# Experts' results stored indirectly to their tokens' rows, and read back with plain transfers

## The chip, the cores and the metric

One Trainium2 chip, of which the kernel uses one core. The metric is device time in microseconds (us) of one launch, measured over several runs. Beside them stands one execution under the hardware profiler. It has a span (first to last instruction) and a time of its own.

## The reference

A Mamba block with residual and layer norm, then a mixture of experts with residual and layer norm. The change touches only the second part, on 4096 tokens of 512 float32 numbers:

```python
scores = jax.nn.sigmoid(xt @ gate_w.T)                    # 4096 x 8
top_scores, top_idx = jax.lax.top_k(scores, 2)
top_scores = top_scores / (sum(top_scores) + 1e-20) * 2.5
h = einsum('td,edh->eth', xt, w1);  u = einsum('td,edh->eth', xt, w3)
y = einsum('eth,ehd->etd', silu(h) * u, w2)               # h has 352 columns
routed = einsum('etd,te->td', y, combine)                 # two experts a token
shared = silu(xt @ sw1) * (xt @ sw3) @ sw2
out = layernorm(x + routed + shared)
```

## The kernel before

`mamba` runs first and leaves the tokens in the DRAM tensor `x1`, and for most of them `x1` plus the shared expert's result in `out`. `moe` then runs in stages, each engine with its own instruction list and semaphores written by hand.

1. **Routing.** The two experts of every token are found; VectorE computes for each of the 8192 (token, choice) pairs a slot `dest` in a list sorted by expert. Each expert's part of the list is padded to whole tiles of 128, so the list has `MOE_TILES` = 71 tiles, 9088 slots.
2. **The list.** `tiles_of` (VectorE) makes one-hot matrices, `list_tokens` (TensorE, L1326) multiplies them. The sum is the token number of each slot, and 0 where a slot is padding. L1562 copies it into `got`. This runs beside the last four tiles of the shared expert (`KEPT`).
3. **The experts' loop**, 71 tiles. GpSimd gathers a tile's 128 token rows from `x1` with an indirect DMA (L1213) into a ring of four; TensorE transposes them, multiplies with `w13` (L1302) and `w2` (L1316); ScalarE copies the result into one of two `y` buffers (L1422) and issues the store of the tile to `y_rows` (L1424), rows in list order.
4. **The last stage**, `NT` = 32 tiles of 128 tokens. For each, GpSimd issues two gathers from `y_rows` by `dest` (L1229), one for each choice, into `y_pair`, a ring of four; SP loads the tile of `out` into the ring `xg`, for tiles 12 and up (tiles 0 to 11 are loaded during the experts, `early_rows`); VectorE adds both, weighted (L1583, twice), and takes row statistics (L1586). After every four tiles it makes the variance (L1594 to L1601), GpSimd takes the power -0.5 (`root`, L1223), VectorE the shift (L1607, placed behind the next tile's sum), and ScalarE scales the four tiles (L1437) and issues their stores (L1439) out of `y_end`, a ring of eight.

GpSimd's list in the last stage is: eight gathers, one `root`, eight gathers, and so on. In the profile `y_pair` and `y_end` have the name `w`, since they lie in the memory of the expert weights `w13`.

Of the kernel before, what the change touches and what calls it, by code (L numbers as in the profile page):

```python
# [5 lines left out]
F32 = mybir.dt.float32  # L6
# [5 lines left out]
P = 128  # L12
# [96 lines left out]
MOE_TILES = TOPK * NTOK // P + E - 1  # L109
LIST_ROWS = MOE_TILES * P  # L110

# [896 lines left out]
def moe(nc, t, counters):  # L1008
# [3 lines left out]
    with ctx:  # L1012
        def sb(name, shape, dt=F32):
            return ctx.enter_context(nc.sbuf_tensor(name, shape, dt))
# [4 lines left out]
        def sems(name, n=RING):  # L1019
            return [sem(f"{name}{i}") for i in range(n)]  # L1020
# [38 lines left out]
        share = sb("share", [P, TOPK, NT])  # L1059
        token = sb("token", [P, NT], U32)  # L1060

# [13 lines left out]
        row = sb("row", [P, P])  # L1075
        token_f = sb("token_f", [P, NT])
        list_row_i = sb("list_row_i", [P, TOPK, NT], U32)
        list_tile_i = sb("list_tile_i", [P, TOPK, NT], U32)
        list_row = sb("list_row", [P, TOPK, NT])
        list_tile = sb("list_tile", [P, TOPK, NT])  # L1080
# [26 lines left out]

        gathered, x_loaded = sems("gathered"), sems("x_in")
        x_turned, x_copied, upped, h_made, g_made, g_turned, g_copied, downed = (
# [15 lines left out]
        def _(sp):  # L1125
# [36 lines left out]
            for q in range(EARLY):  # L1162
                sp.dma_start(early_rows[q], t["out"][q * P:(q + 1) * P, :]).then_inc(early_loaded, 16)
            for q in range(EARLY, NT):
                i = q % RING
                if q < EARLY + RING:
                    sp.wait_ge(x_turned, KEPT + max(range(i, MOE_TILES, RING)) + 1)
                else:
                    sp.wait_ge(added, TOPK * (q - RING) + 1)
                sp.dma_start(xg[:, i], t["out"][q * P:(q + 1) * P, :]).then_inc(x_loaded[i], 16)  # L1170

        @block.gpsimd
        def _(pool):
# [23 lines left out]
            then(pool.iota(slot_i[:], pattern=[[1, MOE_TILES]], base=0, channel_multiplier=0))  # L1197
            then(pool.iota(token[:], pattern=[[P, NT]], base=0, channel_multiplier=1))
            then(pool.iota(row_i[:], pattern=[[1, P]], base=0, channel_multiplier=0))
            assert steps == CONSTANTS  # L1200


            pool.wait_ge(dest_made, 1)
            pool.wait_ge(list_made, 1)
            for q in range(MOE_TILES):
# [5 lines left out]
                else:  # L1211
                    pool.wait_ge(r_turned, KEPT - RING + i + 1)
                pool.indirect_dma_start(xg[:, i], None, t["x1"],  # L1213
                                        bass.IndirectOffsetOnAxis(ap=got[:, q:q + 1], axis=0)).then_inc(gathered[i], 16)

            for n in range(2):
                pool.wait_ge(y_stored[n], 16 * ((MOE_TILES + 1 - n) // 2))

# [5 lines left out]

            for q in range(NT):
                if q >= RING:
                    pool.wait_ge(added, TOPK * (q - RING + 1))
                for c in range(TOPK):
                    pool.indirect_dma_start(y_pair[:, q % RING, c], None, t["y_rows"],  # L1229
                                            bass.IndirectOffsetOnAxis(ap=dest[:, c, q:q + 1], axis=0)).then_inc(gathered[q % RING], 16)  # L1230
                if q >= END_TILES and q % END_TILES == END_TILES - 1:
                    root(q // END_TILES - 1)
            root(NT // END_TILES - 1)
# [127 lines left out]
        def _(act):  # L1361
# [52 lines left out]
            def give_y(q):  # L1414
                n = q % 2
                act.wait_ge(downed, KEPT + q + 1)

                if q < 2:
                    act.wait_ge(kept_stored[n], 16 * KEPT // 2)
                else:  # L1420
                    act.wait_ge(y_stored[n], 16 * (q // 2))
                act.activation(y[:, n], y_ps[:], ACT.Copy).then_inc(y_made, 1)  # L1422
                act.wait_ge(y_made, KEPT + q + 1)
                act.dma_start(t["y_rows"][q * P:(q + 1) * P, :], y[:, n]).then_inc(y_stored[n], 16)  # L1424

# [18 lines left out]
        def _(dve):  # L1444
# [12 lines left out]
            then(dve.tensor_copy(row[:], row_i[:]))  # L1457
            then(dve.tensor_copy(token_f[:], token[:]))
            dve.wait_ge(logits_scored, 1)
# [47 lines left out]
            def tiles_of(m):  # L1507
# [4 lines left out]
                if m >= 2:  # L1512
# [6 lines left out]
                dve.wait_ge(tile_hot_step, m + 1)  # L1519
                dve.tensor_tensor(hot_tile, hot_tile, token_f[:, own].unsqueeze(1).unsqueeze(3).to_broadcast(each),  # L1520
                                  ALU.mult).then_inc(tile_hot_made, 1)
# [31 lines left out]
            for g in range(KEPT):  # L1553
                for m in range(LIST_PACE * g, min(LIST_PACE * (g + 1), LIST_PARTS)):
                    tiles_of(m)
                gate_u(g, g == 0)
                if g > 0:
                    add_kept(g - 1)
                copy_g(g, g == 0)
                if LIST_PACE * g < LIST_PARTS <= LIST_PACE * (g + 1):  # L1560
                    dve.wait_ge(listed, LIST_PARTS)
                    dve.tensor_copy(got[:], list_ps[:, 0:MOE_TILES]).then_inc(list_made, 1)  # L1562
            owners()
# [6 lines left out]
            def add_up(q):  # L1570

                n = q % END_RING
                i = q % RING
                dve.wait_ge(gathered[i], 16 * (len(range(i, MOE_TILES, RING)) + TOPK * (q // RING + 1)))
                if q >= END_RING:
# [96 lines left out]
```

## Time and profile before

| | |
|---|---|
| median of 3 runs | 2963.81 us (2962.18 to 2964.71) |
| profiled execution, its own time | 2964.35 us |
| its span | 2962.6 us |
| stage of the experts (about) | 2270 to 2851 us of the span |
| last stage | 2851 to 2962.6 us |
| PE / DVE / ACT / POOL busy over the span | 82% / 68% / 58% / 67% |

PE is TensorE, DVE is VectorE, ACT is ScalarE, POOL is GpSimd; SPq, ACTq and POOLq are the queues in which these engines issue DMAs. The busy shares are means over stages that have nothing in common, so the stages are read one by one below. The DMA share is that of 16 engines.

### The profile page before, as it was taken

To read this page: it belongs to the slowest core of one execution; us is meant where nothing else is said; L and a number is where in the kernel's file an instruction comes from. 1 tells how busy PE (TensorE), PEld (TensorE's weight loads), DVE (VectorE), ACT (ScalarE), POOL (GpSimd) and SP (SyncE) were. 2 spreads that over 40 slices of the span, in tenths; PEclk is the share of its full clock that TensorE was granted. 3 is DMA by queue.
4 is the path that set the end of the run, shared out by engine and by line. 5 is a ranking of instruction groups with operands and counts; after the bars stand their busy time and mean duration, and the time that the engine had idled before them with its cause. 6 is when DMAs were issued, how large, how long until landed. Compare 5 with 4: busy or idle time off the path is not lost. (4 is left out here: it accounts for less than half of the span.)

```text
span 2962.6 us, 31042 instructions
## 1 busy us (share of the span) xinstructions
PE 2414.7 (82%) x9769; PEld 1454.1 (49%) x9769; DVE 2024.2 (68%) x2349; ACT 1720.3 (58%) x2702; POOL 1990.3 (67%) x750
## 2 busy tenths in 40 slices
PE   7668778987887898788789778877867999999940
PEld 2344554554454455445445544544545566665520
DVE  2688988988888898888889888898852111111137
ACT  4767787787778678677867777777410121112112
POOL 0988997988889789888978888899601111111136
PEclk9789889998999999899899989988869999999975
DMA  3545554556455544555554554455346222211148
GB/s 121 161 150 161 179 175 152 164 168 191 145 173 174 169 158 163 184 158 171 167 176 154 168 177 167 156 160 184 113 162 239 65 67 68 64 64 65 64 135 298
DMA packets 188606, 446.48 MB, mean 151 GB/s; under 512 B 21784, under 2 KB 21912, under 8 KB 187160
## 3 DMA queue, kind: packets, MB, share of 16 engines
q1 hardware_dynamic: 158208, 373.70, 38.9%
q0 software_dynamic: 10800, 35.40, 3.9%
q10 hardware_dynamic: 19440, 35.40, 3.1%
q8 instruction: 84, 1.38, 0.2%
q14 instruction: 74, 0.61, 0.1%
HBM read 400.00 MB, written 44.42 MB: 150 GB/s over the span
## 5 line engine op out<-in xcount | busy, mean ns | idle before, releaser
L965 DVE TENSOR_TENSOR_SCAN v<-ps,v 128x512 f32<-128x512 f32 x1024 | 1200.1, 1206 | 118.6 <-ACT ps L663 99.8
L463 POOL TENSOR_TENSOR v<-du,b_bc 128x2048 f32<-128x2048 f32 x256 | 1160.9, 4539 | 149.8 <-PE ps L850 129.6
L663 ACT ACTIVATE ps<-delta,a_neg 128x512 f32<-128x512 f32 x1024 | 691.0, 690 | 295.5 <-DVE v L965 294.5
L803 PE MATMUL ps<-xn_t,w_in 128*128 128x512 f32 x1024 | 533.7, 671 | 151.2 <-DVE u L925 95.6
L850 PE MATMUL ps<-ident,v 128*128 128x128 f32 x4096 | 555.9, 285 | 85.0 <-POOL v L471 83.0
L850 PEld LDWEIGHTS ps<-ident,v 128*128 128x128 f32 x4096 | 499.2, 148 | 236.4 <-issue 136.8
L1213 POOL DMA_INDIRECT xg<-x_dram,got x71 | 67.5, 951 | 567.1 <-PE moe_ps L1293 476.4
L973 DVE TENSOR_TENSOR v<-v,ps 128x1024 f32<-128x1024 f32 x352 | 420.9, 1196 | 40.2 <-ACT ps L671 40.1
L471 POOL TENSOR_TENSOR v<-v,c_bc 128x1024 f32<-128x1024 f32 x160 | 377.7, 2361 | 59.9 <-DVE v L965 59.7
L803 PEld LDWEIGHTS ps<-xn_t,w_in 128*128 128x128 f32 x1024 | 211.2, 217 | 402.6 <-issue 241.0
L1302 PE MATMUL moe_ps<-w,xt 128*128 (+1 forms) x1200 | 373.9, 465 | 1.8 <-ACT xt L1391 1.5
L1302 PEld LDWEIGHTS moe_ps<-w,xt 128*128 128x128 f32 x1200 | 225.4, 193 | 117.2 <-issue 6.5
L1535 DVE TENSOR_TENSOR gated<-moe_ps,act_h 128x352 f32<-128x352 f32 x75 | 39.3, 525 | 348.2 <-ACT act_h L1397 348.2
L671 ACT ACTIVATE ps<-c_bc 128x512 f32<-128x512 f32 x352 | 211.1, 600 | 94.7 <-DVE v L973 86.3
L839 PE MATMUL ps<-w_out,sres 128*128 128x512 f32 x512 | 235.7, 605 | 18.5 <-DVE acc L949 17.7
L1397 ACT ACTIVATE act_h<-moe_ps 128x352 f32<-128x352 f32 x75 | 34.8, 464 | 348.5 <-PE moe_ps L1302 348.5
L925 DVE SCALAR_TENSOR_TENSOR u<-ps,conv_w,u 128x511 f32<-128x511 f32 (+2 forms) x192 | 143.7, 748 | 119.7 <-ACT u L592 115.1
L1316 PE MATMUL moe_ps<-w,gt 128*128 (+3 forms) x450 | 205.9, 593 | 1.8 <-DVE gt L1544 1.8
L822 PE MATMUL ps<-x_in,w_f 128*128 128x512 f32 x336 | 153.9, 601 | 3.4 <-ACT sres L615 2.5
L839 PEld LDWEIGHTS ps<-w_out,sres 128*128 128x128 f32 x512 | 94.7, 195 | 117.1 <-issue 96.3
L1543 DVE COPY gt<-moe_ps 128x256 f32<-128x256 f32 x75 | 31.8, 424 | 168.1 <-PE moe_ps L1308 168.1
L1422 ACT ACTIVATE y<-moe_ps 128x512 f32<-128x512 f32 x71 | 42.4, 597 | 142.2 <-PE moe_ps L1316 142.2
(176 smaller groups left out, 2489.7 us busy)
## 6 DMA issues: line engine op xcount, KB each, us to landing
b_bc<-bc_rows_dram SPq DMA_DIRECT2D x256, 512.0 KB, 4.5
c_bc<-bc_rows_dram SPq DMA_DIRECT2D x512, 256.0 KB, 3.9
w_in<-w_in_dram SPq DMA_DIRECT2D x128, 256.0 KB, 2.9
y_rows_dram<-y ACTq DMA_DIRECT2D x71, 256.0 KB, 2.0
w<-w_dram SPq DMA_DIRECT2D x9, 1408.0 KB, 12.7
w_f<-w_f_dram SPq DMA_DIRECT2D x42, 256.0 KB, 6.3
x_in<-x_dram SPq DMA_DIRECT2D x8, 1024.0 KB, 7.6
acc<-x_dram SPq DMA_DIRECT2D x8, 1024.0 KB, 8.0
```

Of the source, the lines that this page charges most:

```text
L463: pool.tensor_tensor(v[:, k % RING_V], du[:, GW * g:GW * (g + 1)].unsqueeze(2).to_broadcast(each), b_bc[:, k % RING_BC].unsqueeze(1).to_br ...
L471: pool.tensor_tensor(h, h, c_bc[:, k % RING_BC, 1].unsqueeze(1).to_broadcast([P, GW, L]), ALU.mult).then_inc(odd_weighed, 1)
L663: act.activation(da_ps[s % RING_DA][:], delta[:, blk], ACT.Exp, scale=a_neg[:, blk, state:state + 1]).then_inc(da_made, 1)
L671: act.activation(c_ps[:], c_bc[:, k % RING_BC, n], ACT.Copy).then_inc(c_copied, 1)
L803: last = pe.matmul(bank[:], w_in[:, n % W_RING, c], xn_t[:, c, :], start=c == 0, stop=c == KC - 1)
L822: last = pe.matmul(bank[:], w_f[:, n % F_RING, c], x1_t[:, c], start=c == 0, stop=c == KC - 1)
L839: last = pe.matmul(bank[:], sres[:, g * GB + j, tt * P:(tt + 1) * P], w_out[:, g * GB + j], start=j == 0, stop=j == GB - 1)
L850: return pe.matmul(y_ps[tt // 2][:, (tt % 2 * GW + j) * P:(tt % 2 * GW + j + 1) * P], src[:, tt * P:(tt + 1) * P], ident[:], is_transpose= ...
L965: dve.tensor_tensor_scan(h, da_ps[s % RING_DA][:], h, 0.0, ALU.mult, ALU.add).then_inc(scanned, 1)
L973: dve.tensor_tensor(h, h, c_ps[:].unsqueeze(1).to_broadcast([P, GW, L]), ALU.mult).then_inc(weighed, 1)
L1302: last_mm = pe.matmul(out[:, 0:HID], xt[:, 0, c], w13[:, e, c, lo:lo + HID], start=c == 0, stop=c == KC - 1)
L1316: last_mm = pe.matmul(y_ps[:], gt[0:hi - lo, n], w2[0:hi - lo, e, n], start=n == 0, stop=n == len(HC) - 1)
```

## The change

The list that TensorE makes now sums `goal` = 2 (token + 1) + choice in place of the token. The result, `put`, is a row of a DRAM tensor `y_rows` of 2 x 4097 rows: the results of a token lie side by side, its first choice's and then its second's. A padded slot has `put` = 0, a row that nobody reads. `got`, the token to gather, is now worked out from `put` with four more VectorE instructions. GpSimd stores a tile's result with an indirect DMA by `put`, in the experts' loop, six gathers later than the tile's own; ScalarE no longer issues a store there. Each store waits for the one before it. In the last stage GpSimd has the eight `root`s only, and SP loads both results of 128 tokens with one plain transfer of 512 KB.

```diff
@@ constants and tiles
-LIST_ROWS = MOE_TILES * P
+PUT_LAG = 6
-        token = sb("token", [P, NT], U32)
+        put = sb("put", [P, MOE_TILES], U32)
-        token_f = sb("token_f", [P, NT])
+        goal = sb("goal", [P, TOPK, NT])
+        goal_i, token_i, token_f = list_row_i, slot_i, owner
@@ SP, last stage
-            for q in range(EARLY, NT):
+            for q in range(EARLY, EARLY + RING):
                 i = q % RING
-                if q < EARLY + RING:
-                    sp.wait_ge(x_turned, KEPT + max(range(i, MOE_TILES, RING)) + 1)
-                else:
-                    sp.wait_ge(added, TOPK * (q - RING) + 1)
+                sp.wait_ge(x_turned, KEPT + max(range(i, MOE_TILES, RING)) + 1)
                 sp.dma_start(xg[:, i], t["out"][q * P:(q + 1) * P, :]).then_inc(x_loaded[i], 16)
+            for n in range(2):
+                sp.wait_ge(y_stored[n], 16 * ((MOE_TILES + 1 - n) // 2))
+            for q in range(NT):
+                i, at = q % RING, TOPK * (P * q + 1)
+                if q >= RING:
+                    sp.wait_ge(added, TOPK * (q - RING + 1))
+                sp.dma_start(y_pair[:, i], t["y_rows"][at:at + TOPK * P, :].rearrange("(p c) d -> p c d", c=TOPK)).then_inc(pair_loaded[i], 16)
+                if q >= EARLY + RING:
+                    sp.dma_start(xg[:, i], t["out"][q * P:(q + 1) * P, :]).then_inc(x_loaded[i], 16)
@@ GpSimd
-            then(pool.iota(token[:], pattern=[[P, NT]], base=0, channel_multiplier=1))
+            then(pool.iota(goal_i[:], pattern=[[1, TOPK], [TOPK * P, NT]], base=TOPK, channel_multiplier=TOPK))
-            pool.wait_ge(dest_made, 1)
+            def put_y(q):
+                pool.wait_ge(y_made, KEPT + q + 1)
+                if q > 0:
+                    pool.wait_ge(y_stored[(q - 1) % 2], 16 * ((q + 1) // 2))
+                pool.indirect_dma_start(t["y_rows"], bass.IndirectOffsetOnAxis(ap=put[:, q:q + 1], axis=0),
+                                        y[:, q % 2], None).then_inc(y_stored[q % 2], 16)
@@ in the loop over the 71 tiles, behind the gather
-            for n in range(2):
-                pool.wait_ge(y_stored[n], 16 * ((MOE_TILES + 1 - n) // 2))
+                if q >= PUT_LAG:
+                    put_y(q - PUT_LAG)
+            for q in range(MOE_TILES - PUT_LAG, MOE_TILES):
+                put_y(q)
@@ last stage
-            for q in range(NT):
-                if q >= RING:
-                    pool.wait_ge(added, TOPK * (q - RING + 1))
-                for c in range(TOPK):
-                    pool.indirect_dma_start(y_pair[:, q % RING, c], None, t["y_rows"],
-                                            bass.IndirectOffsetOnAxis(ap=dest[:, c, q:q + 1], axis=0)).then_inc(gathered[q % RING], 16)
-                if q >= END_TILES and q % END_TILES == END_TILES - 1:
-                    root(q // END_TILES - 1)
+            for n in range(NT // END_TILES - 1):
+                root(n)
@@ ScalarE, give_y
-                act.wait_ge(y_made, KEPT + q + 1)
-                act.dma_start(t["y_rows"][q * P:(q + 1) * P, :], y[:, n]).then_inc(y_stored[n], 16)
@@ VectorE
-                dve.tensor_tensor(hot_tile, hot_tile, token_f[:, own].unsqueeze(1).unsqueeze(3).to_broadcast(each),
+                dve.tensor_tensor(hot_tile, hot_tile, goal[:, :, own].unsqueeze(3).to_broadcast(each),
-                    dve.tensor_copy(got[:], list_ps[:, 0:MOE_TILES]).then_inc(list_made, 1)
+                    then(dve.tensor_copy(put[:], list_ps[:, 0:MOE_TILES]))
+                    then(dve.tensor_scalar(token_i[:], put[:], TOPK // 2, None, ALU.logical_shift_right))
+                    then(dve.tensor_copy(token_f[:], token_i[:]))
+                    then(dve.tensor_scalar(token_f[:], token_f[:], -1.0, 0.0, ALU.add, ALU.max))
+                    dve.tensor_copy(got[:], token_f[:]).then_inc(list_made, 1)
-                dve.wait_ge(gathered[i], 16 * (len(range(i, MOE_TILES, RING)) + TOPK * (q // RING + 1)))
+                dve.wait_ge(pair_loaded[i], 16 * (q // RING + 1))
```

GpSimd's list before, at the end of the experts' loop and in the last stage (`w` is `y_pair`, read from list order by `dest`):

```order
L1229 DMA w<-y_rows_dram,dest 128x512
L1223 TENSOR_TENSOR rstd<-var,minus_halves 128x4 [waits row_vared]
L1229 DMA w<-y_rows_dram,dest 128x512 [waits added]
L1229 DMA w<-y_rows_dram,dest 128x512
L1229 DMA w<-y_rows_dram,dest 128x512 [waits added]
L1229 DMA w<-y_rows_dram,dest 128x512
L1229 DMA w<-y_rows_dram,dest 128x512 [waits added]
L1229 DMA w<-y_rows_dram,dest 128x512
L1229 DMA w<-y_rows_dram,dest 128x512 [waits added]
L1229 DMA w<-y_rows_dram,dest 128x512
L1223 TENSOR_TENSOR rstd<-var,minus_halves 128x4 [waits row_vared] x2
```

So before, each `root` stood behind the eight gathers of a later group.

GpSimd's list now, from the last gather of the experts' loop to its end (L1217 is the indirect store, L1229 the gather of token rows, L1240 the `root`):

```order
L1217 DMA y_rows_dram<-y,put 8194x512 [waits y_stored0,y_made]
L1229 DMA xg<-x_dram,got 128x512 [waits x_turned]
L1217 DMA y_rows_dram<-y,put 8194x512 [waits y_stored1,y_made]
L1217 DMA y_rows_dram<-y,put 8194x512 [waits y_stored0,y_made]
L1217 DMA y_rows_dram<-y,put 8194x512 [waits y_stored1,y_made]
L1217 DMA y_rows_dram<-y,put 8194x512 [waits y_stored0,y_made]
L1217 DMA y_rows_dram<-y,put 8194x512 [waits y_stored1,y_made]
L1217 DMA y_rows_dram<-y,put 8194x512 [waits y_stored0,y_made]
L1217 DMA y_rows_dram<-y,put 8194x512 [waits y_stored1,y_made]
L1240 TENSOR_TENSOR rstd<-var,minus_halves 128x4 [waits row_vared] x8
```

The gathers that stood between the `root`s are gone; a store stands behind each gather of token rows, and six stores behind the last one.

SP's queue at the start of the last stage, before:

```order
L1170 DMA xg<-out_dram 128x512 [waits x_turned] x4
L1170 DMA xg<-out_dram 128x512 [waits added] x16
```

Before, SP had the tiles of `out` alone. SP's queue at the same place now (`w` is `y_pair`):

```order
L1169 DMA xg<-out_dram 128x512 [waits x_turned] x4
L1177 DMA w<-y_rows_dram 128x1024 [waits y_stored1,y_stored0]
L1177 DMA w<-y_rows_dram 128x1024 x3
L1177 DMA w<-y_rows_dram 128x1024 [waits added] x13
L1179 DMA xg<-out_dram 128x512
L1177 DMA w<-y_rows_dram 128x1024 [waits added]
L1179 DMA xg<-out_dram 128x512
```

The loads of both results now stand in SP's queue, the first behind the last store of the experts, and from tile 16 on each is followed by the load of the tile of `out`.

## Rows read from the trace of the kernel before

**Rows 1.** Busy time of each engine by stretch (us), clock, DMA share, GB/s.
```profile
core 0: us, PE busy (x) PEld busy (x) DVE busy (x) ACT busy (x) POOL busy (x), PEclk, DMA share, GB/s
2400.00:2800.00 400.00, 400.00 (x1436) 239.82 (x1435) 57.15 (x150) 81.20 (x150) 47.35 (x50) 1.00 0.20 66
...
2900.00:2930.00 30.00, 0.00 (x0) 0.00 (x0) 24.65 (x46) 9.01 (x12) 23.35 (x23) 0.50 0.94 330
```
**Rows 2.** Timeline where the experts end and the last stage begins: start, length, instruction.
```profile
2830.95 0.60 ACT L1422 ACTIVATE y<-moe_ps 128x512 f32<-128x512 f32 x1 [1.98 <-PE moe_ps L1316]
...
2839.04 0.60 ACT L1422 ACTIVATE y<-moe_ps 128x512 f32<-128x512 f32 x1 [1.98 <-PE moe_ps L1316]
...
2846.68 0.60 ACT L1422 ACTIVATE y<-moe_ps 128x512 f32<-128x512 f32 x1 [2.11 <-PE moe_ps L1316]
...
2850.64 0.60 ACT L1422 ACTIVATE y<-moe_ps 128x512 f32<-128x512 f32 x1 [3.37 <-PE moe_ps L1316]
2851.27 0.33 ACTq L1424 DMA_DIRECT2D y_rows_dram<-y  x1
2853.54 0.95 POOL L1229 DMA_INDIRECT w<-y_rows_dram,dest  x1 [48.23 <-DMA y_rows_dram<-y]
2854.80 0.95 POOL L1229 DMA_INDIRECT w<-y_rows_dram,dest  x1 [0.30 <-issue]
...
2858.37 1.54 DVE L1583 SCALAR_TENSOR_TENSOR w<-w,share 128x512 f32<-128x512 f32 x2 [10.74 <-DMA w<-y_rows_dram,dest]
```
**Rows 3.** Timeline of one group of four tiles in the last stage.
```profile
2934.94 0.16 DVE L1607 SCALAR_TENSOR_TENSOR shift<-pair,rstd 128x4 f32<-128x4 f32 x1 [1.20 <-POOL rstd L1223]
2935.05 0.77 DVE L1583 SCALAR_TENSOR_TENSOR w<-w,share,xg 128x512 f32<-128x512 f32 x1
...
2942.59 0.75 DVE L1583 SCALAR_TENSOR_TENSOR w<-w,share,xg 128x512 f32<-128x512 f32 x1
...
2944.17 0.69 DVE L1586 BATCH_NORM_STATS2 row_stats<-w 128x6 f32<-128x512 f32 x1
2944.57 0.95 POOL L1229 DMA_INDIRECT w<-y_rows_dram,dest  x1 [0.30 <-issue]
2945.55 1.05 POOL L1223 TENSOR_TENSOR rstd<-var,minus_halves 128x4 f32<-128x4 f32 x1
2946.63 0.16 DVE L1607 SCALAR_TENSOR_TENSOR shift<-pair,rstd 128x4 f32<-128x4 f32 x1 [1.77 <-POOL rstd L1223]
```
**Rows 4.** Timeline, the end of the last group.
```profile
2954.04 0.17 DVE L1601 TENSOR_SCALAR var<-var 128x4 f32<-128x4 f32 x1
...
2960.06 0.34 ACTq L1439 DMA_DIRECT2D out_dram<-w  x1
```
**Rows 5.** DMA queues in the stretch 2853 to 2963 us: packets, MB, share.
```profile
q0 software_dynamic: 5120, 16.78, 47.8%
q10 hardware_dynamic: 4608, 8.39, 20.0%
q1 hardware_dynamic: 2304, 4.20, 10.5%
```
**Rows 6.** Five of the stretches of 5 us, columns as in rows 1.
```profile
2905.00:2910.00 5.00, 0.00 (x0) 0.00 (x0) 3.65 (x10) 0.00 (x0) 4.07 (x5) 0.50 1.04 411
...
2915.00:2920.00 5.00, 0.00 (x0) 0.00 (x0) 4.72 (x12) 0.44 (x1) 3.78 (x5) 0.50 1.03 387
2920.00:2925.00 5.00, 0.00 (x0) 0.00 (x0) 2.48 (x5) 1.35 (x2) 4.17 (x5) 0.50 1.00 366
...
2930.00:2935.00 5.00, 0.00 (x0) 0.00 (x0) 2.79 (x8) 0.00 (x0) 4.10 (x4) 0.50 1.04 413
...
2940.00:2945.00 5.00, 0.00 (x0) 0.00 (x0) 4.53 (x11) 0.00 (x0) 3.78 (x5) 0.50 1.02 395
```
**Rows 7.** Issue to landing: L1424; L1213 from 2300 to 2500, then 2792 to 2800; L1229.
```profile
DMA to landing us min/median/max: 2.0/2.0/2.9
...
DMA to landing us min/median/max: 3.2/3.3/3.8
...
DMA to landing us min/median/max: 4.1/4.1/4.1
...
DMA to landing us min/median/max: 3.4/5.1/7.3
```
**Rows 8.** DMA issues of the program (KB each, median to landing); L329's own landing times.
```profile
b_bc<-bc_rows_dram SPq DMA_DIRECT2D x256, 512.0 KB, 4.5
...
DMA to landing us min/median/max: 3.3/4.5/7.3
```
**Rows 9.** Timeline where the list is copied.
```profile
2247.39 0.22 DVE L1562 CAST got<-moe_ps 128x71 uint32<-128x71 f32 x1
...
2251.82 0.52 DVE L1535 TENSOR_TENSOR gated<-moe_ps,act_h 128x352 f32<-128x352 f32 x1 [4.21 <-ACT act_h L1397]
```
**Rows 10.** Waits from 2850 us on: total, times, longest.
```profile
DVE shift L1607 <- POOL rstd L1223: 15.8, 8, 3.7
...
DVE w L1583 <- DMA w<-y_rows_dram,dest: 13.0, 5, 10.7
```
**Rows 11.** Issue to landing from 2920 to 2935 us: L1170's loads, then L1439's stores.
```profile
DMA to landing us min/median/max: 6.1/6.9/7.6
...
DMA to landing us min/median/max: 6.5/8.1/9.7
```
**Rows 12.** A stretch of 5 us while the experts' weights load, columns as in rows 1.
```profile
2245.00:2250.00 5.00, 5.00 (x19) 3.00 (x18) 1.35 (x4) 0.00 (x0) 0.00 (x0) 1.00 1.05 444
```

More of the change, by code:

```diff
@@ L1106, in moe @@
             sem(n) for n in ("early_loaded", "tile_hot_step", "tile_hot_made", "listed", "list_made"))
-        gathered, x_loaded = sems("gathered"), sems("x_in")
+        gathered, x_loaded, pair_loaded = sems("gathered"), sems("x_in"), sems("pair_loaded")
         x_turned, x_copied, upped, h_made, g_made, g_turned, g_copied, downed = (
@@ L1457, in _ @@
             then(dve.tensor_copy(row[:], row_i[:]))
-            then(dve.tensor_copy(token_f[:], token[:]))
+            then(dve.tensor_copy(goal[:], goal_i[:]))
             dve.wait_ge(logits_scored, 1)
@@ L1664 @@
     t["x1"] = nc.dram_tensor("x1_dram", (NTOK, DM), F32, kind="Internal").ap()
-    t["y_rows"] = nc.dram_tensor("y_rows_dram", (LIST_ROWS, DM), F32, kind="Internal").ap()
+    t["y_rows"] = nc.dram_tensor("y_rows_dram", (TOPK * (NTOK + 1), DM), F32, kind="Internal").ap()
     t["out"] = nc.dram_tensor("out_dram", (NTOK, DM), F32, kind="ExternalOutput").ap()
```

## The prediction

> **What bounds the kernel now.** I read the stretches first, then the timeline at the two ends of the last stage, then its waits and its DMA queues. In the experts' loop TensorE is busy 400.00 of 400 us at full clock, while GpSimd has 47.35 us and the DMA engines a fifth [rows 1]. A tile takes 8.09 us there (from one copy of `y` at 2830.95 to the next at 2839.04) [rows 2], so nothing that the change adds on GpSimd, VectorE or the DMA engines counts unless it grows to about a tile's length. In the last stage TensorE is idle and GpSimd (23.35 of 30 us), VectorE (24.65) and the DMA engines (0.94) are all nearly full [rows 1].
>
> The timeline says which sets the pace. Two consecutive shifts lie 11.69 us apart, which is one group of four tiles [rows 3]. In that time GpSimd issues eight gathers, each 0.95 us with 0.30 us between them, so 10.0 us, and one root of 1.05 us; with the gap around the root that is 11.3 us or more. VectorE asks for the shift when its variance is long made, and waits 1.77 us, because the root stands behind the gathers in GpSimd's list [rows 3]. Over the stage these waits are 15.8 us in 8 times; gathered data alone costs VectorE 13.0 us, of which 10.7 are the start [rows 10]. So GpSimd's list is the bound, VectorE and the DMA engines stand close behind it.
>
> **The change, part by part.**
>
> *Experts' loop.* GpSimd gets one indirect store a tile: by the gather's row 1.25 us, so it is busy 2.5 us of 8.08. The gathers behind it in GpSimd's list are issued when a slot of the ring of four comes free, three tiles before their data is used, 24 us, against a landing of 3.3 us [rows 7]. The new wait of a store for the one before it (8 us earlier) holds only if a store lands later than about 7.8 us. ScalarE loses 71 issues of 0.33 us; TensorE does not wait for it, so nothing. All of it: 0. The cover is the busy TensorE; if it went, 2.5 us a tile is what there is to pay.
>
> *The list.* Four more VectorE instructions on 128x71, 0.22 us each by the copy that stands there [rows 9], about 1.0 us with their waits. VectorE is idle 4.21 us before its next product [rows 9], and the first gathers wait for the last kept tile, some 12 us later. The product with `goal` has the same 568 columns as that with the token. 0.
>
> *The seam.* Before: the last result is copied at 2851.24, its store lands at 2853.3, two gathers are issued, the first sum starts at 2858.37 [rows 2]. Now: an indirect store from 2851.35, then a load of 512 KB, then the first sum. The trace has no indirect store. From below: the plain store lands in 2.0 us, and an indirect issue is 0.6 us longer, so 2.6. From above: no gather of the last stage took more than 7.3 us, under load [rows 7]. In the quiet loop a gather lands in 3.3 us [rows 7]. The last tiles of the list are padding, all 128 rows of them the same row; the gathers between 2792 and 2800 us, which read one row 128 times, took 4.1 us [rows 7]. I take 4.0: landing at 2855.3. The load: 512 KB took 4.5 us in the median beside other traffic and 3.3 at least [rows 8]; here nothing else runs, so 3.5 from SP's issue, with 0.3 us of semaphores. First sum at 2859.1, 0.7 us later than before (between -1.2 and +5).
>
> *The last stage by VectorE.* With the gathers gone, GpSimd is free when the variance is made; root and its semaphores take 1.1 us, a tile's sum takes 2.2, so the shift waits for nothing. From the shift's end at 2935.05 to 2942.59 there are three tiles and the variance (7.54 us), from there the fourth tile to 2944.86 (2.27), and 0.11 for the shift: 9.92 us a group in place of 11.69 [rows 3]. Eight groups: 8 x 9.81 + 7 x 0.11 = 79.2 us from the first sum to the last variance. Before, this was 2954.21 - 2858.37 = 95.8 us [rows 2, 4]. So the last variance is at 2938.3. Behind it the same root, shift, four scalings and stores: 2962.6 - 2954.2 = 8.4 us [rows 4], end at 2946.7.
>
> *The last stage by DMA.* The bytes don't change: 16.78 + 8.39 + 4.20 = 29.4 MB [rows 5], that is 0.52 MB a tile of results, 0.26 stored, and 0.26 of `out` for the last 16 tiles. Tiles 0 to 15 move 0.79 MB each, 3.15 MB a group, 317 GB/s at 9.92 us: not a limit. Groups four to seven also load `out`: 4.19 MB a group. In the five stretches of 5 us where the share is 1.00 or more the rates are 411, 387, 366, 413 and 395, mean 394 GB/s [rows 6]; at that a group takes 10.6 us, 0.7 more than VectorE, 2.9 us over four groups. The loads run up to three tiles ahead, which pays for about a third: I take 2.0. Bounds: 0 at 444 GB/s, the weights' rate [rows 12]; and 7.0 if a group stays at today's 11.7.
>
> The gathers' own queue moved 16.78 MB in 47.8% of 110 us, 319 GB/s of occupied engine time, SP's queue 364 [rows 5]. So the plain loads should not be worse per byte.
>
> The Trainium skill speaks against this gain (HBM Reference, Specifications): the effective bandwidth of one core is about 358 GB/s. The rows with 411, 413 and 444 GB/s on one core show more than that [rows 6, 12]. By that rule the second half would stay at 4.19 MB / 358 = 11.7 us a group, which is the first rival below.
>
> *Sum.* 2946.7 + 2.0 = 2948.7 us of span, 13.9 less than 2962.6. The profiled execution's own time was 1.75 above its span; the median of the runs is 1.2 above that span, and I compare with the median: 2949.9, called 2950.
>
> **The rivals.**
>
> *The DMA engines hold the second half.* For it: the share of 0.94 at 330 GB/s already [rows 1], and stores that land only after 8.1 us in the median late in the stage [rows 11]; the ring of eight in `y_end` gives a store about 6.7 us before VectorE wants its buffer at the new pace. Against it: 394 GB/s in full stretches, and a third of the traffic leaves GpSimd's queue. Price: groups four to seven stay at 11.7 us, 7.0 us in place of the 2.0 in the sum: 2955.
>
> *The writes to the one padding row go one after another.* 9088 slots hold 8192 results, so 896 rows are written to row 0, and the last three tiles at least look like padding alone. Each store waits for the one before it. If 128 writes to one row take 0.1 us each, a store lands after 12.8 us. The results of tiles 68 to 70 are ready at 2839.7, 2847.3 and 2851.2 [rows 2], so the last lands at 2839.7 + 3 x 12.8 = 2878.1, 22.8 us later than I take, and the time is 2973: slower by 9. It decides against the change from a landing of 9.9 us (2839.7 + 3 x 9.9 = 2869.4, which is the 2855.3 of above and the whole gain of 14). Against it: 128 reads of one row cost 0.8 us more than spread ones [rows 7], and I know no reason in the rows for writes to cost 12 times that. The Trainium skill says of such a scatter (DMA: Bandwidth & Descriptors, Rules for kernel authors) that each duplicate's write goes out on its own; no row here shows what that costs.
>
> *Loads land too late.* Sum and load share a ring of four. At a landing of 6 us with 0.4 us of issue and 1.5 us of sums, the ring turns in 7.9 us, below four tiles (9.9). It would need 8 us. In a milder case (the indirect store at 6, the first load at 4.5, rate 366) the time is 2950 + 2 + 1 + 1.5 = 2954.5, inside the range. The loads of `out` landed after 6.9 us in the median late in the stage [rows 11], so this joins the first rival.
>
> *The change doesn't get its chance:* a cost in the experts' loop, such as gathers that come too late behind the stores. 0.2 us a tile would be 14 us, and the time 2964, no change. TensorE's data is loaded 24 us ahead, so little speaks for it.
>
> **How the numbers follow.** Forecast, 2946 to 2953: 0.60. DMA engines hold, or late loads, 2953 to 2958: 0.24. Row 0 serial, from 2958 up: 0.08, of which 0.06 slower and 0.02 no change. No gain by a cost in the loop: 0.08, of which 0.05 are no change and 0.01 slower, and 0.02 still a gain. A measurement of this kernel tells about 0.2% (6 us) from no change. So faster: 0.60 + 0.24 + 0.02 = 0.86, within 0.2% 0.07, slower 0.07. The range goes from 2945.5 (store at 2.6, load at 3.3, rate no limit: 2950 - 2.0 - 1.6, rounded down for what VectorE may gain beside an idle GpSimd) to 2957.5 (the first rival with a seam of 2 us more).
>
> **What would show it.** Right: no wait of the shift for the root but the last; shifts 9.9 to 10.0 us apart in the first four groups and about 10.5 in the last four; first sum at about 2859; the last copy of `y` still at 2851.2; the indirect stores land in 3 to 4 us, and in about 4 at the end. Wrong: the last `y` copied later (cost in the loop); a gap over 10 us before the first load (row 0); groups of 11 us and more with VectorE waiting for `y_rows` or for its own stores at a share near 1 (DMA).

## The result and the profile after

The changed kernel takes 2946.05 us (median of 4 runs, 2941.4 to 2947.09) where the kernel before takes 2963.36. The ratio is 0.9941, with a 95% interval of 0.9925 to 0.9957. That is 17.3 us less; 13.9 were forecast. The time lies in the range, 4 us below the forecast and close to the lower end of 2945.5. In two later sets of runs the changed kernel took 2945.28 and 2947.47 us, 18.9 and 18.7 less than the kernel before in the same sets.

Stretches of the changed kernel's last stage, of 5 us and one of 35 us: busy time of PE, PEld, DVE, ACT and POOL, then TensorE's granted clock, the DMA share and GB/s.

```profile
2870.00:2875.00 5.00, 0.00 (x0) 0.00 (x0) 4.83 (x7) 3.25 (x4) 0.00 (x0) 0.50 0.86 268
...
2885.00:2890.00 5.00, 0.00 (x0) 0.00 (x0) 4.72 (x13) 0.68 (x1) 1.48 (x1) 0.50 0.92 337
...
2900.00:2905.00 5.00, 0.00 (x0) 0.00 (x0) 4.83 (x8) 2.44 (x3) 0.00 (x0) 0.50 1.03 408
2905.00:2910.00 5.00, 0.00 (x0) 0.00 (x0) 4.49 (x12) 0.95 (x2) 1.48 (x1) 0.50 1.05 413
...
2915.00:2920.00 5.00, 0.00 (x0) 0.00 (x0) 4.29 (x11) 0.81 (x1) 1.48 (x1) 0.50 1.05 415
...
2895.00:2930.00 35.00, 0.00 (x0) 0.00 (x0) 32.19 (x66) 10.56 (x13) 5.91 (x4) 0.50 1.04 409
```

The reader is to see two things against [rows 1, 6]. GpSimd has one instruction in 10 us where it was the fullest list. VectorE is busy 4.7 to 4.8 of 5 us up to 2900 us. From 2900 to 2930 us it falls a little short of that in every second stretch, while the DMA engines move 408 to 415 GB/s without a break.

Who waits in the changed kernel from 2850 us on (waiter, releaser, us in total, times, longest):

```profile
POOL rstd L1240 <- DVE var L1614: 74.5, 8, 15.6
...
DVE w L1596 <- DMA w<-y_rows_dram: 11.7, 1, 11.7
...
POOL y_rows_dram L1217 <- DMA y_rows_dram<-y,put: 4.0, 1, 4.0
DVE w L1596 <- DMA xg<-out_dram: 1.2, 3, 0.5
DVE shift L1620 <- POOL rstd L1240: 1.1, 1, 1.1
```

GpSimd now waits for VectorE's variance. The shift waits once, at the very end, where it waited 8 times and 15.8 us in all [rows 10]. VectorE waits for data once at the start, and then three times, 1.2 us together, for the tile of `out`.

The timeline of the changed kernel at the seam (start, length, instruction):

```profile
2846.29 0.97 POOL L1217 DMA_INDIRECT y_rows_dram<-y,put  x1 [6.67 <-ACT y L1433]
...
2849.39 0.60 ACT L1433 ACTIVATE y<-moe_ps 128x512 f32<-128x512 f32 x1 [3.37 <-PE moe_ps L1327]
2851.27 0.97 POOL L1217 DMA_INDIRECT y_rows_dram<-y,put  x1 [4.00 <-DMA y_rows_dram<-y,put]
2854.45 5.53 SPq L1177 DMA_DIRECT2D w<-y_rows_dram  x5
2858.09 1.54 DVE L1596 SCALAR_TENSOR_TENSOR w<-w,share 128x512 f32<-128x512 f32 x2 [11.72 <-DMA w<-y_rows_dram]
```

In this execution the last store went 1.3 us after the end of the last copy of `y` (2849.99), since the store before it had landed late. In the second and third profile it goes 0.3 us after the copy, so the wait cost 1.0 us. The last store landed after 3.2 us, and the first load of 512 KB was there 3.6 us after SP issued it.

Two consecutive groups of the changed kernel early in the stage, and behind them the shifts of the next three groups:

```profile
2879.48 0.15 DVE L1620 SCALAR_TENSOR_TENSOR shift<-pair,rstd 128x4 f32<-128x4 f32 x1
...
2887.09 1.48 POOL L1240 TENSOR_TENSOR rstd<-var,minus_halves 128x4 f32<-128x4 f32 x1 [8.18 <-DVE var L1614]
...
2889.13 0.15 DVE L1620 SCALAR_TENSOR_TENSOR shift<-pair,rstd 128x4 f32<-128x4 f32 x1
...
2898.79 0.15 DVE L1620 SCALAR_TENSOR_TENSOR shift<-pair,rstd 128x4 f32<-128x4 f32 x1
...
2908.45 0.15 DVE L1620 SCALAR_TENSOR_TENSOR shift<-pair,rstd 128x4 f32<-128x4 f32 x1
...
2918.65 0.15 DVE L1620 SCALAR_TENSOR_TENSOR shift<-pair,rstd 128x4 f32<-128x4 f32 x1
...
2928.90 0.15 DVE L1620 SCALAR_TENSOR_TENSOR shift<-pair,rstd 128x4 f32<-128x4 f32 x1
```

The shifts are 9.65 us apart, where they were 11.69 [rows 3], and none of them has a wait behind its name. The last two steps shown are longer, 10.20 and 10.25 us; they lie in the stretch of 408 to 415 GB/s.

**Where the time went.** I cut each profile at five points: TensorE's first transposition of an expert tile, the end of the last copy of `y`, the first weighted sum, the end of the last variance, and the end of the span. The table holds every run below too; times in us.

| kernel | first expert tile at | loop | seam | last stage | tail | span | median |
|---|---|---|---|---|---|---|---|
| before | 2270.4 | 580.9 | 7.1 | 95.8 | 8.4 | 2962.6 | 2963.4 |
| changed | 2268.9 | 581.1 | 8.1 | 78.9 | 8.4 | 2945.3 | 2946.0 |
| changed, second time | 2270.6 | 581.0 | 7.2 | 79.2 | 8.4 | 2946.3 | 2945.3 |
| changed, third time | 2271.6 | 581.2 | 7.1 | 78.8 | 8.4 | 2947.1 | 2947.5 |
| gathers kept | 2269.4 | 581.0 | 8.9 | 94.9 | 9.5 | 2963.6 | 2965.4 |
| plain stores | 2269.3 | 581.0 | 5.7 | 78.5 | 8.4 | 2942.9 | 2945.3 |
| two loads a tile | 2267.6 | 581.2 | 7.2 | 80.1 | 8.4 | 2944.4 | 2947.0 |
| root moved (of before) | 2267.9 | 581.3 | 7.1 | 98.9 | 8.8 | 2964.0 | 2967.3 |
| spare rows | 2267.2 | 581.1 | 6.5 | 79.4 | 8.4 | 2942.6 | 2944.9 |
| split tail | 2271.8 | 581.3 | 7.0 | 78.5 | 7.2 | 2945.8 | 2947.7 |
| all to row 0 | 2268.8 | 580.9 | 7.2 | 79.1 | 8.4 | 2944.3 | 2946.2 |
| fewer statistics | 2269.1 | 581.3 | 7.3 | 77.0 | 8.4 | 2943.1 | 2944.8 |
| three small things | 2272.4 | 580.9 | 6.9 | 78.8 | 7.2 | 2946.2 | 2947.7 |

The column of the first expert tile lies ahead of nearly all that these kernels change, and it moves between 2267.2 and 2272.4. So a difference of 2 us in the totals says little; the columns behind it say more. In the pair of before and changed the difference of 17.3 us is 1.5 ahead of the change, -0.2 in the loop, -1.0 at the seam, 17.0 in the last stage, and nothing in the tail.

### The profile page after: what moved, and what is told of

Same layout as the page of the kernel before. It is cut to its first block and busy times, and to the rows that moved or that the text cites. A ratio compares the mean times of both kernels' runs of the same rounds, so it can differ in the third digit from the quotient of the medians.

```text
span 2945.3 us, 31083 instructions
## 1 busy us (share of the span) xinstructions
PE 2414.1 (82%) x9769; PEld 1454.0 (49%) x9769; DVE 2024.6 (69%) x2353; ACT 1719.8 (58%) x2702; POOL 1997.7 (68%) x757
## 5 line engine op out<-in xcount | busy, mean ns | idle before, releaser
L1229 POOL DMA_INDIRECT xg<-x_dram,got x71 | 68.9, 970 | 357.0 <-PE moe_ps L1304 262.6
L1217 POOL DMA_INDIRECT y_rows_dram<-y,put x71 | 70.1, 987 | 186.7 <-ACT y L1433 179.0
```

## Experiments

**1. Keep the gathers.** Is it that GpSimd no longer issues them, or that the data now lies side by side?

```diff
@@ SP, last stage
-                sp.dma_start(y_pair[:, i], t["y_rows"][at:at + TOPK * P, :].rearrange("(p c) d -> p c d", c=TOPK)).then_inc(pair_loaded[i], 16)
@@ GpSimd, last stage: as before, but from the new rows
+            for q in range(NT):
+                if q >= RING:
+                    pool.wait_ge(added, TOPK * (q - RING + 1))
+                for c in range(TOPK):
+                    pool.indirect_dma_start(y_pair[:, q % RING, c], None, t["y_rows"],
+                                            bass.IndirectOffsetOnAxis(ap=goal_at[:, c, q:q + 1], axis=0)).then_inc(gathered[q % RING], 16)
+                if q >= END_TILES and q % END_TILES == END_TILES - 1:
+                    root(q // END_TILES - 1)
```

> The changed kernel, but its last stage reads the new rows with 64 gathers on GpSimd, as the kernel before did (one more constant table, and one row of y_rows filled once). Theory (GpSimd's list of 8 gathers and a root set the pace of the last stage): the shifts are 11.7 us apart again and nearly the whole gain is gone, 2962 to 2966 us. Rival (the results lay scattered in memory and are now read from neighbouring rows, and that is what made it faster): groups near 10 us, 2947 to 2952.

It took 2965.41 us, ratio 1.0006 (0.9996 to 1.0015): no gain at all. The last stage takes 94.9 us, and its shifts are 11.5 to 11.9 us apart. Its waits from 2850 us on:

```profile
POOL w L1253 <- issue: 16.1, 55, 0.3
...
DVE shift L1633 <- POOL rstd L1247: 13.9, 8, 3.1
...
POOL w L1253 <- DVE w L1609: 2.4, 8, 0.3
```

The same waits in the kernel before, for the gathers alone (L1229):

```profile
POOL w L1229 <- issue: 15.5, 53, 0.3
...
POOL w L1229 <- DVE w L1583: 3.7, 10, 0.9
```

The two kernels have the same picture. Nearly every gather follows the one before it after 0.3 us ("issue" is a gap in which the engine waits for nothing that the profile shows), and GpSimd waits for VectorE to free a buffer for only 3.7 and 2.4 us. So the list itself is full. Reading neighbouring rows by gathers is worth 0.9 us in the stage and nothing in the total. The gain is that the list of GpSimd is empty, and the place of the results in memory only makes that possible. The tail is 1.1 us longer here. That time lies behind the landing of the last store: 1.6 us from there to the end of the span, against 0.5 in the kernel before. What it is stays open.

**2. Two loads in place of one.** The counterpart: plain loads, but with the gathers' piece of 2 KB.

```diff
-                sp.dma_start(y_pair[:, i], t["y_rows"][at:at + TOPK * P, :].rearrange("(p c) d -> p c d", c=TOPK)).then_inc(pair_loaded[i], 16)
+                rows = t["y_rows"][at:at + TOPK * P, :].rearrange("(p c) d -> p c d", c=TOPK)
+                for c in range(TOPK):
+                    sp.dma_start(y_pair[:, i, c], rows[:, c]).then_inc(pair_loaded[i], 16)
```

> The changed kernel with two loads of 256 KB a tile (2 KB a partition each) in place of one of 512 KB (4 KB a partition). Theory (what matters is that GpSimd does not issue them; VectorE is now the bound): within 2 us of the changed kernel, 2944 to 2948, with a little more waiting in the last three groups. Rival (the longer runs in memory are what made the loads fast): the last four groups go to 11 us and more, 2950 to 2955.

2947.01 us, ratio 0.9948 (0.9932 to 0.9965); the last stage 80.1 us, 1.2 more than with one load, and VectorE's waits for `out` are 2.1 us in place of 1.2. From 2900 to 2930 us the DMA engines move 401 GB/s, against 411 with one load, and the two long groups take 10.55 and 10.49 us. So the size of the pieces is worth about a microsecond, and the theory holds. Against experiment 1 the issuing engine and the kind of DMA differ, and the pieces don't.

**3. Plain stores.** What do the indirect stores cost?

```diff
-                if q >= PUT_LAG:
-                    put_y(q - PUT_LAG)
-            for q in range(MOE_TILES - PUT_LAG, MOE_TILES):
-                put_y(q)
@@ ScalarE, give_y
+                act.wait_ge(y_made, KEPT + q + 1)
+                act.dma_start(t["y_rows"][q * P:(q + 1) * P, :], y[:, n]).then_inc(y_stored[n], 16)
```

> The changed kernel, but ScalarE stores each tile with a plain transfer in list order, as before, and GpSimd stores nothing; the last stage reads the wrong rows with the same plain loads. Theory (the indirect stores are hidden by TensorE, and cost only at the seam): the last stage takes the same 79 us, the seam from the last copy of y to the first sum falls from 8.1 us to about 6 (store 2.0, load 3.5), 2943 to 2945. Rival (the indirect stores cost something in the experts' loop): 2940 or below, with the last copy of y more than 1 us earlier.

2945.34 us, ratio 0.9938 (0.9922 to 0.9955). This kernel leaves out the right order: it stores in list order and loads as if the rows lay by token, with transfers of the same sizes. The loop takes 581.0 us, against 581.0 to 581.2 in the changed kernel's three profiles, so 71 indirect stores cost nothing there. The seam of this kernel:

```profile
2850.30 0.33 ACTq L1431 DMA_DIRECT2D y_rows_dram<-y  x1
2852.33 1.75 SPq L1177 DMA_DIRECT2D w<-y_rows_dram  x4
2855.99 1.54 DVE L1594 SCALAR_TENSOR_TENSOR w<-w,share 128x512 f32<-128x512 f32 x2 [9.34 <-DMA w<-y_rows_dram]
```

From the store to SP's load 2.0 us, to the first sum 3.7 more. The price of the indirect stores is all at the seam: 5.7 us here, against 8.1, 7.2 and 7.1 in three profiles of the changed kernel.

**4. Move the root.** If the waits of the shift were the cost [rows 10], it would be enough to put each root ahead of the two gathers before it, in the kernel before.

```diff
+                if q >= END_TILES and q % END_TILES == END_TILES - 1:
+                    root(q // END_TILES - 1)
                 for c in range(TOPK):
                     pool.indirect_dma_start(y_pair[:, q % RING, c], ...)
-                if q >= END_TILES and q % END_TILES == END_TILES - 1:
-                    root(q // END_TILES - 1)
```

> The kernel before with each root placed in front of the two gathers that stood before it. Theory (GpSimd needs 11.3 us a group whatever the order): the shifts stay 11.3 to 11.7 us apart, 2959 to 2963. Rival (the cost was the root's place behind the gathers, so the wait of the shift, 15.8 us in all): 2947 to 2952.

Neither came. It is slower than before: 2967.34 us, ratio 1.0015 (1.0006 to 1.0025), the last stage 98.9 us. Its waits:

```profile
DVE w L1583 <- DMA w<-y_rows_dram,dest: 29.7, 12, 10.8
...
POOL rstd L1223 <- DVE var L1601: 9.0, 5, 6.7
...
DVE shift L1607 <- POOL rstd L1223: 2.4, 2, 1.2
```

The shift's wait fell from 15.8 to 2.4 us and VectorE's wait for gathered data rose from 13.0 [rows 10] to 29.7. The root now keeps the gathers back: in four groups it waits 0.5 to 0.9 us for the variance, and it takes up to 1.47 us where it took 1.05. The shifts are 12.2 to 13.1 us apart. So the 15.8 us were not a cost that could be taken away alone: in this full list the wait shows at whatever stands last in it. My own 11.3 us for a group whatever the order was wrong too, since it left out that a root waits, and that single issues of a gather take up to 1.46 us.

**5. All stores to one row.** The slower rival of the prediction, measured by itself.

```diff
                     then(dve.tensor_copy(put[:], list_ps[:, 0:MOE_TILES]))
+                    then(dve.tensor_scalar(put[:], put[:], 0, None, ALU.bitwise_and))
```

The gathers then all take token 0, and the last stage's loads read `x1` in the same shape, so it leaves out the real results.

> The changed kernel with every list entry set to 0: all 71 stores write row 0 with all of their 128 rows, all gathers read token 0, and the last stage loads from x1 in the same shape. It measures the price of repeated rows. Theory: a store lands in 3.1 to 3.3 us as the last ones do, the loop is as long as before, total 2944 to 2949. Rival (my slower case: writes to one row go one after another): 10 us or more for a store, the loop grows by 2 us and more a tile.

The one run took 2946.18 us, and the loop takes 580.9 us. The landing of the stores (L1217) from 2300 to 2700 us:

```profile
DMA to landing us min/median/max: 3.2/3.2/4.6
```

A store of 128 rows to one row lands in 3.2 us, not in 10, and the loop is as long as before. The theory holds, and the rival is out.

**6. Spare rows.** No store names a row twice.

```diff
+                    then(dve.tensor_copy(token_f[:], put[:]))
+                    then(dve.tensor_scalar(pad[:], token_f[:], 0.0, None, ALU.is_equal))
+                    then(dve.scalar_tensor_tensor(token_f[:], pad[:], spare[:], token_f[:], ALU.mult, ALU.add))
+                    then(dve.tensor_copy(put[:], token_f[:]))
```

> The changed kernel, but each padded slot stores to a spare row of its own partition (8194 + partition) in place of row 0, so no row is named twice within a store; four more small VectorE instructions. Theory (128 writes to one row cost about 0.5 us each time over spread ones, 3.2 against 2.7): the last stores land in 2.7 us, the last one starts 0.5 to 1.5 us earlier, 0.5 to 2 us less than the changed kernel. Rival (the long landing of the next to last store, 4.2 us, comes from the load of out beside it): the same landings, the same time.

2944.95 us, beside 2945.28 of the changed kernel in the same set: not told apart. The last store of this kernel, from 2848 to 2854 us, lands so:

```profile
DMA to landing us min/median/max: 2.7/2.7/2.7
```

Experiments 5 and 6 together give the price: 128 writes of 2 KB to one row land 0.5 us later than 128 writes to 128 rows. The seam is 6.5 us where it was 7.1 to 8.1. The 4.2 us of the next to last store in the first profile of the changed kernel are another matter. Ten of the 71 stores land in 3.9 to 5.1 us in each of its three profiles, and spare rows don't change that: ten in 4.0 to 5.0. In the kernel of experiment 1, with the same stores, none takes more than 3.6. In the loop they hold nothing up. In the second and third profile the last slow one is the third from the end (3.9 us), where the next result is 7.6 us away; only in the first is it the next to last. The rival, a load of `out` beside it, is out as well: the last of these loads had landed 7.8 us before that store was issued. What makes a store slow stays open.

**7. Fewer statistics.** How near is the next bound? The row statistics of tiles 8 to 31 are left out.

```diff
-                dve.bn_stats(stats[:, n], y_end[:, n]).then_inc(row_stated, 1)
+                if q < END_RING:
+                    dve.bn_stats(stats[:, n], y_end[:, n]).then_inc(row_stated, 1)
+                else:
+                    dve.sem_inc(row_stated, 1)
```

> The changed kernel without the row statistics of tiles 8 to 31 (VectorE's work on such a tile falls by 0.6 us, from 2.17 to about 1.55; the sums and all transfers stay). It asks how far the DMA engines are from being the bound. Theory (at 4.19 MB a group the last groups are at the DMA engines' limit of about 410 GB/s): groups two and three fall to 7.2 to 8 us, groups five to seven stay at 10.2 us; the stage ends 4 to 6 us earlier. Rival (the loads still have room, the waits of 1.2 us are only latency): all groups from the second on fall by 2.4 us, the stage by 15 us.

The one run took 2944.82 us. VectorE has 24 x 0.6 = 14 us less to do, and the stage is only 1.9 us shorter (77.0). Its stretches of 10 us:

```profile
2880.00:2890.00 10.00, 0.00 (x0) 0.00 (x0) 8.48 (x17) 4.82 (x6) 1.53 (x1) 0.50 0.96 332
2890.00:2900.00 10.00, 0.00 (x0) 0.00 (x0) 6.59 (x15) 3.84 (x6) 1.01 (x1) 0.50 1.04 411
2900.00:2910.00 10.00, 0.00 (x0) 0.00 (x0) 6.74 (x15) 3.03 (x5) 1.01 (x1) 0.50 1.04 413
2910.00:2920.00 10.00, 0.00 (x0) 0.00 (x0) 6.72 (x14) 2.94 (x4) 1.01 (x1) 0.50 1.04 413
```

From 2890 us on VectorE is busy 6.6 to 6.7 of 10 us, and the DMA engines move 411 to 413 GB/s, no more than beside the busier VectorE. The shifts are 9.2, 8.0 and 9.0 us apart at first, then 10.25, 10.36 and 10.20: 4.19 MB a group at 411 GB/s is 10.2 us. So the theory holds in the mechanism, and the saving was smaller than the 4 to 6 us expected, since the faster tiles reach this limit earlier: the third step is 9.0 and not under 8, and the fourth, 9.66 in the changed kernel, is 10.25 here. It tells what the changed kernel is: bound by VectorE at 9.66 us a group up to the fourth step, and by the DMA engines at 10.2 us in the two behind it.

**8. Split the tail, and a version with three small things.** In the first, VectorE scales tiles 30 and 31 while ScalarE scales 28 and 29, and SP issues the stores of VectorE's two.

```diff
@@ VectorE, behind the last shift
+            dve.wait_ge(shifted, NT // END_TILES)
+            for q in range(NT - 2, NT):
+                n = q % END_RING
+                dve.tensor_scalar(y_end[:, n], y_end[:, n], rstd[:, n:n + 1], shift[:, n:n + 1], ALU.mult, ALU.add).then_inc(late_made, 1)
```

> The changed kernel, but of the last four tiles VectorE scales the last two beside ScalarE, and SP stores them. Theory (behind the last variance everything is one chain: root, shift, four scalings of 1.23 us, store): the end comes 2.2 to 2.5 us earlier, 2943.5. Rival (the stores' landing sets the end, not the scalings): less than 1 us.

The tail is 7.2 us, 1.2 less and not 2.2 to 2.5. The median of the runs, 2947.66 us, shows no gain beside the 2945.28 of the changed kernel in the same set. The split tail's end:

```profile
2939.94 0.81 ACT L1452 ACTIVATE w<-w,shift,rstd 128x512 f32<-128x512 f32 x1 [4.83 <-DVE shift L1626]
2939.94 1.00 DVE L1638 TENSOR_SCALAR w<-w,rstd,shift 128x512 f32<-128x512 f32 x2
...
2942.01 0.34 ACTq L1454 DMA_DIRECT2D out_dram<-w  x1
```

The scalings are done 2.5 us sooner, but the last store, issued at 2942.0, ends the span at 2945.8, after 3.8 us. Before, the last one was issued at 2960.06 [rows 4] and the span ended 2.5 us later. Four stores of 256 KB now come within 1.5 us: the DMA share is 1.03 from 2942 to 2944 us, and the last store lands after 3.2 us, where it landed after 2.0. Both theories have a part.

The last version joins this tail, the spare rows of experiment 6, and 14 early tiles of `out`:

```diff
-END_TILES, END_RING, EARLY = 4, 8, 12
+END_TILES, END_RING, EARLY = 4, 8, 14
-            (yg[:].rearrange("p n c d -> p (n c d)"), 4)) for n in range(count)]
+            (yg[:].rearrange("p n c d -> p (n c d)"), 4), (y[:, 2:4].rearrange("p n d -> p (n d)"), 2)) for n in range(count)]
```

> The changed kernel with three small things: spare rows for the padded slots, 14 in place of 12 tiles of out loaded during the experts (two free rows of y), and the last two tiles scaled by VectorE and stored by SP. From the traces: seam 0.5 to 1.5 us less, 0.5 us less waiting in the last groups, tail 1.2 us less; stage and tail together 2 to 3 us below the changed kernel of the same call, about 2943. Rival: the stages ahead move by more than that from run to run, and no difference shows in the median.

> The changed kernel once more, beside the version with the three small things: 2944 to 2948, as in its earlier runs.

2947.67 us, beside 2947.47 of the changed kernel in the same set. Seam, stage and tail together are 92.9 us in its profile and 94.2 in that of the changed kernel, 1.3 less where 2 to 3 were expected, and nearly all of it is the tail. But its first expert tile starts 0.8 us later, and the medians don't tell the two apart. I can't say that it beats the changed kernel.

The changed kernel had also been run beside experiments 5, 6 and the split tail:

> The changed kernel once more, beside the next ones. 2944 to 2948; its last copy of y shows how far the stages ahead of the change move from run to run.

It took 2945.28 us, ratio 0.9935 (0.9921 to 0.9948).

## Why the prediction was right, and which of its steps missed

- *GpSimd's list sets the pace.* Shown: with the gathers kept on GpSimd the gain is nil (1), with the same pieces issued by SP it is there but for about a microsecond (2). The 11.3 us of the list were too few for the 11.69 of a group. Single issues took up to 1.4 us and not 0.95; the eight of a group, their gaps and the root add up to the 11.69.
- *Experts' loop, cost 0.* Right: 580.9 us before and 581.1 after, and 581.0 with plain stores. *The list, cost 0.* The added VectorE instructions took 0.20 us each, and VectorE still waited 3.27 us before its next product, where it had waited 4.21 [rows 9].
- *Seam, +0.7 us.* In the profiles +1.0, 0.0 and 0.0. Two terms were off in opposite ways. The landing of 4.0 us was too much: 3.2 us, and 2.7 without repeated rows, as in most of the loop, where I had also expected 3 to 4. And the wait of a store for the one before it, which I let count only in the loop from a landing of 7.8 us, counts much sooner at the seam, where the last two results come only 4.0 us apart: a landing of 3.2 us gave no wait there (second and third profile), one of 4.2 gave 1.0 us (the first). That the two nearly cancel in the first profile is luck.
- *VectorE's group, 9.92 us.* Measured 9.66. This is the term that was sized worst, 0.26 us eight times, 2.1 us. The three tiles with the variance are 7.41 us and not 7.54: the group that I took from the kernel before had a stop of 0.11 us ahead of its fourth tile, and four other groups of that profile have 7.43 to 7.46. I counted the fourth tile to the end of its statistics, 2.27 us in both kernels, but the shift starts 0.09 us before that end. And the shift adds 0.06 in place of 0.11. The root took 1.48 us and not 1.1, which cost nothing, as the shift comes 2.2 us behind the variance.
- *DMA, +2.0 us.* The stage is 1.8 us longer than eight groups at VectorE's own pace (8 x 9.59 + 7 x 0.06 = 77.1 us). The waits for `out` that the profile names are 1.2 us of it, and the shifts are 10.20 and 10.25 us apart in the fifth and sixth interval. The mechanism was right, but it holds two full groups and a part of the last, not four, and I wrote 10.6 us for one that takes 10.2. The rate of this mix of loads and stores was 408 to 415 GB/s, not the 394 of the mean over five stretches: in those GpSimd's list still held the flow back, and experiment 7 shows the limit. That the term came out near 1.8 is in part luck: fewer groups were held, and at a higher rate, but VectorE's pace, above which the DMA engines cost time, was faster too.
- *Ahead of the change, 0.* Here the pair of profiles shows 1.3 us at the last copy of `y`. It can't be put down to the change: over the thirteen profiles the start of the experts moves by 5.2 us.

These make up the difference: 13.9 forecast, and 1.3 up to the last copy of `y`, -0.2 at the seam and 2.3 in the last stage give 17.3. The 1.3 was in no term; taken as chance, it leaves about 2947.3 us, an estimate from these differences.

The rivals: the DMA engines as the bound of the second half cost 1.8 us and not 7. The Trainium skill's figure behind it (HBM Reference, Specifications) is about 358 GB/s effective for a core, and at 358 GB/s a group would have stayed at 11.7 us. The trace differs, with 409 GB/s over the 35 us from 2895 on and groups of 10.2 us, and the measurement decides. The same section of the Trainium skill (HBM Reference, Specifications) calls that figure each core's share when both cores of a pair stream, and says that a core which streams alone measures well above it, about 425 GB/s. This kernel runs on one core, so the second figure is the one that bears on it: the 415 here lie near it, and the 444 of the weights' loads [rows 12] above it. Writes to one row cost 0.5 us and not 10. The Trainium skill says that each duplicate's write goes out on its own (DMA: Bandwidth & Descriptors, Rules for kernel authors). The landing of 3.2 us for 128 of them is compatible with that; no run here counts the writes.

## What to carry to other kernels

When an engine's list is full of DMA issues that need an index, look for a place where the same index can be used under another engine's cover: here 64 gathers on the path became 71 indirect stores beside a busy TensorE, and plain loads on SP's queue. A wait on an instruction that stands in a full list need not be a cost of its own; moving the root here only moved the wait. Before paying for a faster engine, add up the bytes of the stage: here 14 us less VectorE work bought 1.9 us. And take the pace of a group from several groups, not from one: the one taken here held a stop that the others had not.

## What the runs showed of the hardware

- A power of 128x4 on GpSimd took 1.01 us when VectorE waited (the last of the eight) and 1.48 us beside VectorE's sums (the other seven); before, where VectorE waited for it, 1.05 us.
- The issue of a gather of 128 rows of 2 KB took GpSimd 0.95 us, single ones up to 1.4, with 0.3 us between two.
- An indirect store of 128 rows of 2 KB landed 2.7 us after its issue started, a plain store of the same size after 2.0 [rows 7], a gather of the same size after 3.3 [rows 7]; 128 times one row cost 0.5 us more. Ten of the 71 indirect stores took 3.9 to 5.1 us in the changed kernel and none in experiment 1's, for a reason that no run shows.
- Loads and stores mixed, on one core, ran at 408 to 415 GB/s in the stretches from 2900 to 2930 us with loads in pieces of 4 KB and 2 KB, and at 401 GB/s over the same 30 us with pieces of 2 KB alone.
